# Reciprocal roots of the layer norms beside the first attention, and of one query tile's norm, moved from ScalarE to a power on GpSimd

### Which function is being tuned?

```python
# layer 0 attention: queries and keys are normalised in groups of four components
def quat_norm(q, eps=1e-06):
    r, i, j, k = jnp.split(q, 4, axis=-1)
    n = jnp.sqrt(r * r + i * i + j * j + k * k + eps)
    return jnp.concatenate([r / n, i / n, j / n, k / n], axis=-1)
q = quat_norm(quat_linear(x, qW, qb))
k = quat_norm(quat_linear(x, kW, kb))
v = quat_linear(x, vW, vb)
attn = softmax(q_ @ k_ * scale + mean(sin(J)) * 0.1)      # 16 heads, full 4096 x 4096
out = quat_linear(attn @ v_, oW, ob)

def _layernorm(x, axis=-1, eps=1e-5):
    m = jnp.mean(x, axis=axis, keepdims=True)
    v = jnp.var(x, axis=axis, keepdims=True)
    return (x - m) / jnp.sqrt(v + eps)

x = _layernorm(x + L0_attn(x))
x = _layernorm(x + L0_ffn(x))      # block-quantized activations and weights, 1024 x 1024
x = _layernorm(x + L1_attn(x))     # windowed attention
x = _layernorm(x + L1_ffn(x))      # gated feed-forward with a time shift
```

### What was edited?

The roots `r1` and `r2` of all chunks but those of the last tile (13 of 17) go to GpSimd's list, at the same places of the plan. There an add of the small constant and a power of -0.5 take the place of the logarithm and the exponential. The norm of the query tile of 128 rows (unit `("q", 4, 0)` and `("q", 4, 1)`) goes the same way, on tiles of 128x128, before and after GpSimd starts the load of a block of x. One column of SMALL is set to -0.5. VectorE waits for the power's semaphore in place of the exponential's.

```diff
--- before.py
+++ after.py
@@ -70,7 +70,7 @@
         for i in range(8):
             put("pe", o + 2 * i, "o", T, j, i)
         put("dve", z, "z1", T, j)
-        put("act", z + 5, "r1", T, j)
+        put("pool", z + 5, "r1", T, j)
         put("dve", z + 7, "n1", T, j)
         put("dve", b, "quant", T, j)
         put("pool", b + 8, "xf", T, j)
@@ -79,7 +79,7 @@
         for i, f in enumerate((16, 18, 22, 24, 28, 30, 34, 36)):
             put("pe", b + f, "f", T, j, i)
         put("dve", b + 38, "z2", T, j)
-        put("act", b + 42, "r2", T, j)
+        put("pool", b + 42, "r2", T, j)
         put("dve", b + 45, "n2", T, j)
         put("sp", b + 45, "y2", T, j)
 
@@ -592,8 +592,22 @@
                             g.wait_ge(*at("obw", w - 1))
                         op = g.tensor_tensor(d_, d_, s_, ALU.add if sgn > 0 else ALU.subtract)
                 op.then_inc(*(up("obw", w) if w < 3 else up("obrow")))
+            def rn_pow(u):
+
+                s0 = SQ(UNITS[u][2], 0, 128)
+                g.wait_ge(*at("ssum", u))
+                g.tensor_scalar(s0, s0, 1e-6, None, ALU.add).then_inc(*up("rne", u))
+                g.wait_ge(*at("rne", u))
+                g.tensor_tensor(s0, s0, SMALL[:, 175:176].broadcast_to([128, 128]), ALU.pow).then_inc(*up("rnp", u))
+
+            g.memset(SMALL[:, 175:176], -0.5).then_inc(*up("mhalf"))
+            g.wait_ge(*at("mhalf"))
             for i in range(2, 8):
+                if i == 6:
+                    rn_pow(UIDX[("q", 4, 0)])
                 x_load(i)
+                if i == 6:
+                    rn_pow(UIDX[("q", 4, 1)])
 
             def weight(dst, W_ap, sem):
                 g.dma_start(out=dst.rearrange("p (c n) -> p c n", c=8), in_=W_ap.rearrange("(c p) n -> p c n", p=128)
@@ -606,6 +620,14 @@
                         g.wait_ge(*at("obb"))
                         g.wait_ge(*at("zl%d" % j, T, j))
                         g.tensor_tensor(Z(j), Z(j), OBB, ALU.add).then_inc(*up("xb", T, j))
+                    elif name in ("r1", "r2"):
+                        T, j = k
+                        base = 96 + 16 * j if name == "r1" else 160
+                        var = SMALL[:, base + 13:base + 14]
+                        g.wait_ge(*at(name + "v", T, j))
+                        g.tensor_scalar(var, var, 1e-5, None, ALU.add).then_inc(*up(name + "e", T, j))
+                        g.wait_ge(*at(name + "e", T, j))
+                        g.tensor_tensor(var, var, SMALL[:, 175:176], ALU.pow).then_inc(*up(name + "p", T, j))
                     elif name == "xf":
                         T, j = k
                         g.wait_ge(*at("fbb"))
@@ -704,6 +726,8 @@
                             s.wait_ge(*at("aev", before, 3))
                     s.activation(SQ(h, j, n), PB(4 * (u % 2) + j, 0, n), AF.Square,
                                  bias=BIASB[:, col + oc:col + oc + 1]).then_inc(*up("sq", u, j))
+                if n == 128:
+                    continue
                 s.wait_ge(*at("ssum", u))
                 s.activation(SQ(h, 0, n), SQ(h, 0, n), AF.Ln, bias=1e-6).then_inc(*up("sqln", u))
                 s.wait_ge(*at("sqln", u))
@@ -917,7 +941,7 @@
                 v.wait_ge(*at("s01", u))
                 v.wait_ge(*at("s23", u))
                 v.tensor_tensor(SQ(h, 0, n), SQ(h, 0, n), SQ(h, 2, n), ALU.add).then_inc(*up("ssum", u))
-                v.wait_ge(*at("rn", u))
+                v.wait_ge(*at("rn" if n == 512 else "rnp", u))
                 if kind == "q" and i:
                     v.wait_ge(*at("qst%d" % h, i - 1))
                 for j in range(4):
@@ -991,7 +1015,7 @@
                     elif name == "z1":
                         add_stats("z1", j, T, "omm", 96 + 16 * j, ("xb", T, j))
                     elif name == "n1":
-                        v.wait_ge(*at("r1", T, j))
+                        v.wait_ge(*at("r1" if T == NT - 1 else "r1p", T, j))
                         v.tensor_scalar(Z(j), Z(j), SMALL[:, 108 + 16 * j:109 + 16 * j],
                                         SMALL[:, 109 + 16 * j:110 + 16 * j], ALU.subtract, ALU.mult
                                         ).then_inc(*up("n1", T, j))
@@ -1012,7 +1036,7 @@
                                         B1VB.unsqueeze(1).broadcast_to([128, w // 128, 128]), ALU.add
                                         ).then_inc(*up("prevv", T, j, 1))
                     elif name == "n2":
-                        v.wait_ge(*at("r2", T, j))
+                        v.wait_ge(*at("r2" if T == NT - 1 else "r2p", T, j))
                         if T < NT - 1 and j + 1 < TILES[T][1] // 128:
                             v.wait_ge(*at("tmm", T, j + 1))
                         elif T < NT - 1 and j:
```

### What does the profiler show before the change?

How to read it: one execution, slowest core, us unless ns; L and a number is a source line. 1 busy time by engine, 2 the same in 40 slices (tenths; PEclk the granted TensorE clock), 3 DMA queues, 4 the chain that set the end, 5 groups by cost and what they waited for, 6 DMA issues and landing times.

```text
span 1950.1 us, 51994 instructions; the slowest of 8 cores (1942.4 to 1950.1 us)
## 1 busy us (share of the span) xinstructions
PE 1726.9 (89%) x19118; PEld 793.9 (41%) x19118; DVE 1062.0 (54%) x1733; ACT 1505.6 (77%) x2213; POOL 406.5 (21%) x271
## 2 busy tenths in 40 slices
PE   4999998887888989989889898898887899999996
PEld 2444444432333333333333333333445555555553
DVE  5655554477342244632446323563773578888873
ACT  2334426999999999999999999999226677777772
POOL 4000000000001000110000200002010477777775
PEclk9999999999999999999999999999998799999998
DMA  8322411110411010020100205004806111111101
GB/s 109 87 44 44 76 22 53 38 50 4 136 48 67 4 50 23 21 82 5 50 15 29 82 2 100 7 29 125 152 12 112 38 40 46 46 45 45 45 35 44
DMA packets 59765, 100.55 MB, mean 52 GB/s; under 512 B 21489, under 2 KB 42097, under 8 KB 58114
## 3 DMA queue, kind: packets, MB, share of 16 engines
q1 hardware_dynamic: 37010, 66.72, 10.6%
q0 software_dynamic: 22512, 30.51, 9.3%
HBM read 88.86 MB, written 22.02 MB: 57 GB/s over the span
## 4 chain that ended last, share of the span: by engine, by line
ACT 38%; PE 35%; issue 13%; DVE 9%; DMA 1%; POOL 1%; ACTq 1%; DVEq 0%; POOLq 0%
ACT TE L759 35%; PE PALL L1167 14%; PE PALL L1323 8%; PE PALL L1360 2%; PE PALL L1290 1%; PE PALL L1239 1%; PE PALL L1180 1%; PE PALL L1370 1%; DMA TE<-XF 1%; PE PALL L1217 1%; PE PALL L1341 1%; PE PALL L1405 1%; DVE SMALL L1114 1%; ACTq L758 1%; POOL TY L681 1%
## 5 line engine op out<-in xcount | busy, mean ns | idle before, releaser
L759 ACT ACTIVATE TE<-PALL 128x1024 bf16<-128x1024 f32 x1088 | 1028.6, 1026 | 24.4 <-PE PALL L1180 20.4
L1180 PE MATMUL PALL<-TE,TY 64*128 64x512 bf16 (+1 forms) x2560 | 426.5, 352 | 121.5 <-ACT TE L759 119.9
L1217 PE MATMUL PALL<-TE,TY 128*32 128x512 bf16 (+1 forms) x4608 | 336.5, 367 | 0.8 <-ACT TE L759 0.7
L1180 PEld LDWEIGHTS PALL<-TE,TY 64*128 64x128 bf16 x2560 | 123.5, 93 | 415.8 <-issue 413.6
L1198 PE MATMUL PALL<-TE,TY 128*32 128x256 bf16 x4096 | 201.5, 273 | 0.0
L774 ACT ACTIVATE TY<-PALL,SMALL 128x384 bf16<-128x384 f32 x272 | 156.5, 587 | 48.4 <-DVE SMALL L1075 48.0
L1030 DVE TENSOR_SCALAR TY<-PALL,BIASB 128x512 f32<-128x512 f32 (+1 forms) x40 | 26.8, 671 | 298.0 <-PE PALL L1198 252.7
L705 ACT ACTIVATE TX<-PALL,BIASB 128x512 f32<-128x512 f32 (+1 forms) x104 | 66.5, 660 | 150.0 <-PE PALL L1167 149.8
L613 POOL TENSOR_TENSOR TX<-TX 128x1024 f32<-128x1024 f32 x17 | 40.1, 2360 | 594.9 <-DVE TY L954 594.9
L1167 PE MATMUL PALL<-TE 128*128 128x512 bf16 (+1 forms) x704 | 144.0, 367 | 20.7 <-DMA TE<-XF 20.7
L1198 PEld LDWEIGHTS PALL<-TE,TY 128*32 128x32 bf16 x4096 | 110.4, 97 | 111.6 <-issue 4.3
(11 more groups left out here) (140 smaller groups left out, 2331.1 us busy)
## 6 DMA issues: line engine op xcount, KB each, us to landing
TE<-WOD SPq DMA_DIRECT2D x5, 2048.0 KB, 9.1
TX<-XST SPq DMA_DIRECT2D x17, 512.0 KB, 3.3
TY<-Y2SP POOLq DMA_DIRECT2D x17, 512.0 KB, 3.5
YOUT<-TY SPq DMA_DIRECT2D x17, 512.0 KB, 2.6
TE<-FWD SPq DMA_DIRECT2D x4, 2048.0 KB, 8.3
Y2SP<-TY SPq DMA_DIRECT2D x17, 256.0 KB, 2.9
TE<-XF POOLq DMA_DIRECT2D x8, 512.0 KB, 10.1
TY<-XF POOLq DMA_DIRECT2D x8, 512.0 KB, 9.4
```

The costliest lines, as they stand in the source:

```text
L759: s.activation(EXPS(m), PB(2 * (m % 2), 0, 1024), AF.Exp, scale=0.125).then_inc(*up("exp", m))
L1180: op = t.matmul(PB(2 * (m % 2) + hh, x * w, w), KB(c, (s * k + x) * 128, 128, 64 * hh, 64), QB(c, 0, w, 64 * hh, 64), start=True, stop=Tru ...
L1217: t.matmul(PB(6, 0, w)[p0:p0 + width, :], VB((s + d) * k + x, 128 * c + p0, width), EXPS(m + d)[:, a:a + w], start=(first and d == 0 and x ...
```

### What were the times without the change?

| | |
|---|---|
| time, median of 3 runs | 1952.68 us (1950.90 to 1955.12) |
| the profiled execution, its time | 1951.66 us |
| its span, slowest core (core 1) | 1950.1 us |
| spans of the 8 cores | 1942.4 to 1950.1 us |
| busy TensorE / ScalarE / VectorE / GpSimd | 1726.9 / 1505.6 / 1062.0 / 406.5 us |
| share of ScalarE's exponentials of the first attention (L759) in the chain that ended last | 35% |

### What was predicted before the run?

The prediction took ScalarE to set the pace in the first attention and TensorE before it. Its sum was 1952.7 - 10 + 2.5 = 1945.2 us; it predicted 1945 us, between 1939 and 1953.5 us.

### Did it help?

Change in run time: +1.5%.

The kernel became slower: 1980.3 us in the median, against 1952.3 us before. The ratio to the kernel before is 1.0146, with a 95% interval of 1.0130 to 1.0162; the profiled execution took 1981.15 us, against 1951.66 us of the profiled one before.

The account below looks back on a forecast made before the run.

Parts of the forecast that it names:

- taking 26 roots of 0.44 us out of its queue: First attention: ScalarE loses 26 logarithm and exponential pairs, so the stage can lose 11.4 us; 10 us counted.
- The discount from 11.4 to 10 us: First attention: some roots fall among the products beside it, where TensorE has less slack, so 10 us is counted.
- VectorE's waits for the roots do not matter: First attention: VectorE waits for the root before normalising, but these waits release nothing TensorE needs soon; no size given.
- the term of the narrow tile's norm: Before the attention: add and power of 128x128 on GpSimd, power guessed at 3 us, lose 2.5 us.
- strongest way to the other side: Before the attention: power takes 9 us, stalling TensorE 9 and another 5 or so; kernel near 1957 us; chance of slower 0.12.
- the stall of TensorE behind the first half: Before the attention: the query tile's first half comes about 2.6 us later and TensorE stands that much longer.

### Why was the prediction wrong?

The main cause of the outcome: a power on GpSimd over 128x128 took 20.8 us, twice, on the path of TensorE in the projections. That norm alone on GpSimd made the kernel 39.7 us slower (1991.9 us against 1952.2). With a multiply in the power's place in the full change, it took 1942.2 us.

1. The prediction said that ScalarE sets the pace in the first attention and that taking 26 roots of 0.44 us out of its queue gives back 11.4 us, of which it counted 10. This was right. With these roots alone on GpSimd the kernel took 1941.75 us, 10.5 us less than before; with a spare logarithm and exponential left in the old places it took 1952.35 us, so it is ScalarE's time that is gained. The discount from 11.4 to 10 us, for roots beside which TensorE has less slack, does not show in the attention itself: from its first exponential to its last it became 11.5 us shorter, in the mean of the eight cores, with these roots alone moved. That VectorE's waits for the roots do not matter was right as well: they fell from 37.8 to 13.4 us in the kernel with the spare pair, without any effect on its time. What carried this part was the rows: waits of 20 us of ScalarE for TensorE against 119 us the other way.

2. The step that failed is the term of the narrow tile's norm: a loss of 2.5 us, from a power of 3 us, ten times the share of an add. No row of the kernel before held a power, and both the 3 us and the 9 us of its strongest way to the other side were multiples of an add picked without a measurement behind them. The power measured 20.77 us, 52 times the multiply of the same shape in the same place (398 ns). On ScalarE the same root had taken a logarithm and an exponential of 0.31 us each. The Trainium skill, "GPSIMD Engine Reference", section "Performance versus the Vector engine", gives about 2.6 cycles for each element of a two-input operation, measured on an add; an estimate from that page is 128 x 2.6 / 1.2 GHz = 0.28 us for 128 columns. The multiply comes near it, with 0.40 us; the power, at 20.77 us, does not.

3. The prediction saw where the power would hurt: it named the stall of TensorE behind the first half, and that the second half has one unit of about 7 us to hide in. The places were right and the sizes were not. The first half stalled TensorE by 21.78 us, and the second, which it took to be hidden, by 14.30 us, because the second power starts only after the first half has been evacuated, and 20.8 us do not hide behind one unit. It did not count the clock: after each stall TensorE came back at a granted clock of 0.50 (1.2 GHz), and the 32 matmuls behind it took 9.7 us in place of 7.0, some 5.5 us for the two.

4. The range failed with it. Its high end, 1953.5 us, lay below even the prediction's own strongest way to the other side, 1957 us, and that one took the power at 9 us. An operation whose price no row shows, on the path of the bounding engine and with 128 columns, needed a range that reaches further up. With the stalls as measured, 1952.7 - 10 + (21.78 - 0.94) + 14.30 comes to 1978 us; with the clock's 5.5 us and the attention shorter by 11.8 us instead of 10 it comes to 1981.5 us, near the 1980.3 us measured.

5. The same operation was harmless in the one place and ruinous in the other. In the attention 26 powers of one column cost 570 ns each on an engine that was mostly idle, next to an engine that was full; in the projections two powers of 128 columns stood between TensorE and a free half of PSUM.

### What carries over to other kernels?

Time taken off the engine that sets a stage's pace came back nearly one for one here, even in pieces of 0.4 us: 26 pairs of small activations, 11.4 us in all, moved to a mostly idle engine gave 10.5 us. But price the operation on the new engine by its kind and not by a neighbour's row: here a power cost 52 times a multiply of the same shape, so it was a fit for one column beside the attention and not for 128 on TensorE's path. Before the result of a slow engine is put into a loop with two buffers, ask how much work the bounding engine still has queued ahead of it; here one unit, 7 us, was all there was.

### What did the runs show of the hardware?

GpSimd's power takes 570 ns for one column of 128 partitions and 20,772 ns for 128, which is 159 ns for each further column on the average, while its multiply of 128x128 takes 398 ns. ScalarE's logarithm and exponential cost alike: 0.31 us each for 128x128 and 0.63 us for 128x512. The Trainium skill, "ScalarE: Activation LUTs", section "Step-by-step: what each stage is for", says that ScalarE takes one element per cycle and lane whatever the function; these rows agree, with (631 - 311) / 384 = 0.83 ns for each element. After stalls of 14 to 22 us TensorE restarted at a granted clock of 0.50 (1.2 GHz) and took 3.2 to 3.3 us for its first 8 matmuls of 128x512, where 32 take 7.0 us at 2.4 GHz.
